# Pair 0's values by engine copies, four DMAs a pair, ranks one pair behind, softmax begun by halves, other orders at the tail

## The chip, the cores and the metric

One NeuronCore of one Trainium2 chip runs the kernel. The metric is device time in microseconds, the median of several executions. Five engines work side by side, each with its own queue of instructions that it takes strictly in order, and they meet only through semaphores: TensorE (PE; its weight loads are listed as PEld), VectorE (DVE), ScalarE (ACT), GpSimd (POOL) and SyncE (SP), which here only issues DMAs.

## The reference, cut to what matters

The input x is 32 sequences of 64 tokens of width 128, so 2048 tokens; a context of 32 x 64 rows of width 96 belongs to it. Three sublayers follow each other, each with a residual and a layer norm behind it:

```python
x = layernorm(x + attn(x, key_tokens, value_tokens))     # gelu(x K^T), l2-normalised, times V; 512 key tokens
x = layernorm(x + xattn(x, ctx, Wq, Wk, Wv, Wo, bo))     # 16 heads of 64, softmax over 64 context rows
# experts: one of 8, chosen by argmax of the router's logits
logits = x @ Wr + br; idx = argmax(logits); gate = softmax(logits)[idx]
x = layernorm(x + gate * (gelu(x @ W1[idx] + b1[idx]) @ W2[idx] + b2[idx]))
```

## The kernel before, in words

Tokens are taken in pairs of sequences: pair p is 128 tokens, NT = 16 pairs. The kernel has four stages: the first sublayer for all tokens; an opening, in which the products for the first pairs are made; a loop over pairs for cross attention, router and routing; and a loop over 23 expert tiles.

**Cross attention.** The weights are multiplied into each other beforehand (a_hi, a_lo, b_hi, b_lo), so that per head the context gives keys as wide as x, and values as wide as the output. `group(n)` (L612) makes one group of them on PE into one PSUM bank: a keys group is six matmuls (L624 to L626), a values group three (L632 to L634). A pair has four values groups; two pairs share eight keys groups. `opening` (L297) is the order of the first 20: groups 0 to 7 are keys of pairs 0 and 1, 8 to 11 values of pair 0, 12 to 15 values of pair 1, 16 to 19 keys. The banks go round (`opening_ring` of five, then `ring` of four), and PE waits in `group` until the bank's last group was copied out. ScalarE copies each group (`group_copy`, L855): keys to `kp_all`, values to `z_in`.

**Values move by DMA.** A values group comes out with the pair's two sequences on the two halves of the partitions; the attention wants the two heads of a head pair there. So SP moves `z_in` into `z_all[:, p % 3]` with eight DMAs of 128 KB (`z_apart`, L374), four after the second group and four after the fourth. There is one `z_in`: the first values copy of a pair waits (L863) until the transfers of the pair before it have landed.

**The slot of a pair.** PE's `slot(p)` (L715): router logits of p-1, ranks of p-2, `prob_transposes(p)` (L664, eight transposes in two halves, into banks 0 and 1), four keys groups (for p below 13), `attend(p)` (L674), `cross_scores(p + 2)` (L649, into banks 0 and 1 again) and four values groups of p+2, with the transpose of the normalised rows (L693) in their middle. ScalarE's `slot(p)` (L889): exponentials of p+1 (`exps`, one instruction of 128x1024), the fourth values copy, the two copies of the transposed probabilities (`prob_copy`), the keys copies, `gate_exp`, three values copies with `x2t_copy` between. VectorE's `slot(p)` (L1149): ranks of p-2 read, `choose(p - 1)` (L1113, the router's argmax), `softmax_end(p + 1)` (sum, reciprocal, normalise), the residual and statistics of p, `finish_row(p - 2)`, `norm2(p)`, and `maxes` and `subtract_max` of p+2 (L1077 and L1082, 128x1024 each). POOL makes the inverse deviation (`rstd`, L471) and scatters the finished row of p-2 into `routed_rows` in memory (L483), by the token's place in its expert's region.

**Routing.** `ranks(p)` (L699) counts on PE how many tokens before it chose the same expert; `seen_b` carries the counts from pair to pair. After pair 12, that is before pair PADDED = 13, the counts so far say where each expert's region ends (`pad_at`, L1177), and SP writes eight blocks of empty rows there (L399). The scatter of pair 13 waits for them (L480). At the end the counts give a table of tiles (L1207 to L1223), and SP loads one tile of rows at a time (L411).

**The tail.** PE ends with counts, six filler matmuls, the transposes and attention of pair 15, the routing of pairs 13 to 15 and 22 filler matmuls (L761), which compute nothing. Then the experts: transpose, hidden layer (L773), gelu on ScalarE, projection (L782), and on POOL a power and a scatter to the output (L508).

## Time and profile before

| what | value |
|---|---|
| median of 3 runs | 303.77 us (302.68 to 303.78) |
| the profiled execution | 303.21 us, its span 301.5 us |
| PE busy | 273.5 us, 91% of the span |
| DVE busy | 199.5 us, 66% |
| ACT busy | 168.2 us, 56% |
| POOL busy | 85.2 us, 28% |
| chain that ended last | PE 65%, POOL 11%, issue 9%, DVE 5%, DMA 5% |
| mean granted clock of TensorE | 0.948 |

Times in the trace count from the span's start. A busy share is a mean over stages that differ: the loop over pairs lies roughly between 66 and 226 us, the experts behind 243 us. A granted clock of 1.00 is 2.4 GHz and 0.50 is 1.2 GHz. Of an instruction the trace gives its start, its duration, and how long its engine sat idle before it and what released it.

### The profile page before, as it was taken

What the parts mean: (1) busy time and instruction counts of PE and PEld (TensorE: products, weight loads), DVE (VectorE), ACT (ScalarE), POOL (GpSimd) and SP (SyncE); (2) the same over time, 40 slices, a digit from 0 to 9 for tenths busy, and PEclk for the clock granted to TensorE, in tenths of its full rate; (3) what the DMA queues carried; (4) which work ended last, traced back from release to release, by engine and by line L of the source; (5) the groups of instructions that cost most, each with busy time, mean ns of one, the idle gap of its engine ahead of it and who ended that gap; (6) DMA issues with size and microseconds to landing.
All of it is one profiled execution on the core that took longest, in us unless ns stands there. A gap on an engine that the chain in (4) does not pass through costs nothing.

```text
span 301.5 us, 6711 instructions
## 1 busy us (share of the span) xinstructions
PE 273.5 (91%) x2147; PEld 225.1 (75%) x2147; DVE 199.5 (66%) x677; ACT 168.2 (56%) x393; POOL 85.2 (28%) x132
## 2 busy tenths in 40 slices
PE   8999999969999999999999999998983769999950
PEld 4799987569877977977887797786651259999950
DVE  2458994174757867687686687768676506888870
ACT  2895566374745844864684485476523027666630
POOL 4014634000010122022012102202211301888884
PEclk9999999957999999999999999999996859999995
DMA  3999300660336534633652553464458120222110
GB/s 104 384 401 399 61 2 2 139 139 2 86 72 136 131 81 104 162 79 82 151 120 65 117 136 80 94 142 100 112 131 229 52 54 20 73 56 64 49 35 7
DMA packets 23265, 33.58 MB, mean 111 GB/s; under 512 B 3757, under 2 KB 12847, under 8 KB 22976
## 3 DMA queue, kind: packets, MB, share of 16 engines
q1 hardware_dynamic: 21840, 30.77, 39.2%
q0 software_dynamic: 1248, 2.14, 2.3%
q8 instruction: 18, 0.29, 0.5%
q10 hardware_dynamic: 144, 0.26, 0.4%
q14 instruction: 15, 0.12, 0.1%
HBM read 11.61 MB, written 5.22 MB: 56 GB/s over the span
## 4 chain that ended last, share of the span: by engine, by line
PE 65%; POOL 11%; issue 9%; DVE 5%; DMA 5%; ACT 2%; SPq 2%; POOLq 1%; DVEq 0%; ACTq 0%
PE b L687 9%; PE b L659 8%; POOL out L508 6%; PE b L632 5%; PE b L670 5%; PE b L624 5%; PE b L626 5%; PE b L625 5%; PE b L569 5%; POOL kp_all L517 4%; PE b L634 4%; PE b L633 4%; PE b L773 2%; SPq L381 1%; DMA keyt_in<-in_keyt 1%
## 5 line engine op out<-in xcount | busy, mean ns | idle before, releaser
L865 ACT ACTIVATE z_all<-b 128x512 f32<-128x512 f32 x64 | 37.7, 593 | 62.1 <-PE b L634 54.8
L473 POOL TENSOR_TENSOR ve<-mv,eps 128x1 f32<-128x1 f32 x16 | 3.0, 186 | 145.1 <-DVE mv L1105 145.1
L624 PE MATMUL b<-ctxt_hi,a_hi 96*128 96x256 f32 x128 | 38.9, 304 | 1.4 <-ACT z_all L865 1.2
L626 PE MATMUL b<-ctxt_hi,a_lo 96*128 96x256 f32 x128 | 37.6, 293 | 0.0
L625 PE MATMUL b<-ctxt_lo,a_hi 96*128 96x256 f32 x128 | 37.5, 293 | 0.0
L861 ACT ACTIVATE kp_all<-b 128x512 f32<-128x512 f32 x64 | 35.1, 607 | 4.1 <-PE b L626 2.5
L934 ACT ACTIVATE kp_all<-b,kp_all 128x128 f32<-128x128 f32 x92 | 26.3, 370 | 14.4 <-PE b L773 14.4
L687 PE MATMUL b<-z_all,pt_sb 128*64 128x128 f32 x512 | 31.5, 276 | 1.3 <-ACT pt_sb L882 1.3
L687 PEld LDWEIGHTS b<-z_all,pt_sb 128*64 128x64 f32 x512 | 27.7, 137 | 4.0 <-ACT z_all L865 1.2
L659 PE MATMUL b<-kp_all,x1t_all 128*64 128x512 f32 x128 | 30.3, 594 | 0.0
L632 PE MATMUL b<-b_hi,ctxt_hi 96*128 96x512 f32 x64 | 28.1, 439 | 0.0
L624 PEld LDWEIGHTS b<-ctxt_hi,a_hi 96*128 96x128 f32 x128 | 25.7, 200 | 2.1 <-ACT z_all L865 1.6
L1086 DVE TENSOR_REDUCE prob_sum<-pe_sb 128x16 f32<-128x1024 f32 x16 | 19.4, 1213 | 10.9 <-ACT pe_sb L871 10.9
L508 POOL DMA_INDIRECT out<-kp_all x23 | 25.0, 1088 | 4.8 <-issue 4.8
L773 PE MATMUL b<-kp_all 128*128 128x128 f32 x184 | 26.0, 288 | 0.0
L625 PEld LDWEIGHTS b<-ctxt_lo,a_hi 96*128 96x128 f32 x128 | 25.5, 200 | 0.0
L626 PEld LDWEIGHTS b<-ctxt_hi,a_lo 96*128 96x128 f32 x128 | 25.6, 200 | 0.0
L634 PE MATMUL b<-b_hi,ctxt_lo 96*128 96x512 f32 x64 | 25.2, 394 | 0.0
L782 PE MATMUL b<-w_all,kp_all 128*128 x184 | 24.8, 279 | 0.4 <-DVE kp_all L1256 0.4
L633 PE MATMUL b<-split,ctxt_hi 96*128 96x512 f32 x64 | 25.2, 394 | 0.0
L773 PEld LDWEIGHTS b<-kp_all 128*128 128x128 f32 x184 | 24.1, 204 | 0.0
L632 PEld LDWEIGHTS b<-b_hi,ctxt_hi 96*128 96x128 f32 x64 | 12.1, 188 | 15.6 <-issue 13.0
(138 smaller groups left out, 574.8 us busy)
## 6 DMA issues: line engine op xcount, KB each, us to landing
z_all<-z_all SPq DMA_DIRECT2D x128, 128.0 KB, 2.3
ew_all<-in_experts SPq DMA_DIRECT2D x1, 2576.0 KB, 15.6
routed_rows<-pad_row SPq DMA_DIRECT2D x8, 264.0 KB, 3.0
w_all<-in_w SPq DMA_DIRECT2D x1, 2048.0 KB, 20.1
kp_all<-routed_rows SPq DMA_DIRECT2D x23, 66.0 KB, 1.9
x_in<-in_x SPq DMA_DIRECT2D x2, 512.0 KB, 5.9
x1t_all<-in_xt SPq DMA_DIRECT2D x3, 256.0 KB, 4.1
keyt_in<-in_ctxt SPq DMA_DIRECT2D x8, 96.0 KB, 3.5
```

Of the source, the lines that this page charges most:

```text
L508: g.indirect_dma_start(out=of, out_offset=bass.IndirectOffsetOnAxis(ap=token[:, u, :].bitcast(U32), axis=0), in_=ot[:, u, :], in_offset=No ...
L624: mm(half, ah, ctxt_hi[:, q, :], start=True, stop=False)
L625: mm(half, ah, ctxt_lo[:, q, :], start=False, stop=False)
L626: m = mm(half, al, ctxt_hi[:, q, :], start=False, stop=True)
L632: mm(o, hi, bh, start=True, stop=False)
L633: mm(o, hi, bl, start=False, stop=False)
L634: m = mm(o, lo, bh, start=False, stop=True)
L659: m = mm(bank[half][L * b:L * (b + 1), :].rearrange("q (h k) -> q h k", k=L), x1t_all[:, P * p + L * b:P * p + L * (b + 1)], kp_all[:, q, ...
L687: m = mm(o[L * b:L * (b + 1), :], pt_sb[:, c, L * b:L * (b + 1)], z_all[:, p % 3, b, c, :], start=(c == 0), stop=(c == HP - 1))
L773: m = mm(bank[2 + u % 2][:, P * c:P * (c + 1)], ew[:, u, P * c:P * (c + 1)], xst[:, u % 2, :], start=True, stop=True)
L861: m = a(kp_all[:, at % 2, 2 * g:2 * g + 2, :], o.rearrange("p (c t) -> p c t", t=256), ACT.Copy)
L865: m = a(z_in[:, :, 2 * g:2 * g + 2, :], o.rearrange("p (a c d) -> p a c d", a=2, c=2), ACT.Copy)
```

## The change

Pair 0's values no longer go through `z_in`: VectorE copies the first sequence's half of each group from PSUM to its place in `z_all`, ScalarE the second, two copies of 64x256 each; PE waits for both before it writes the bank again. Pairs 1 to 15 move in four DMAs of 256 KB, after the fourth group. Ranks, the reading of ranks, `finish_row` and the scatter follow one pair behind, not two; PE makes the ranks ahead of `attend`, into bank 7 (the last two pairs into bank 6). Maximum and subtraction run in two halves of eight heads, and PE's waits on them are by halves. In slot 13 ScalarE copies the probabilities ahead of the exponentials, and the counts for the padding are made there. Behind the loop ScalarE does `exps(15)` ahead of `prob_copy(14)`, POOL scatters pair 13 ahead of `rstd(15)`, VectorE and PE take the routing of pairs 14 and 15 in another order, and one filler matmul is gone.

```diff
+        def z_copy(copy, n, b, h2, *how):
+            g = order[n][2]
+            src = bank_of(n)[L * b:L * (b + 1), 256 * h2:256 * (h2 + 1)].rearrange("p (c d) -> p c d", d=D)
+            return copy(z_all[L * h2:L * (h2 + 1), 0, b, 2 * g:2 * g + 2, :], src, *how)
...
             def z_apart(p):
-                for half in range(2):
-                    sp.wait_ge(kz_ok, number[VALUES, p, 2 * half + 1] + 1)
-                    wait(sp, o2_ps, p - 2)
-                    for b in range(2):
-                        for h2 in range(2):
-                            sp.dma_start(z_all[L * h2:L * (h2 + 1), p % 3, b, 4 * half:4 * half + 4, :],
-                                         z_in[L * b:L * (b + 1), h2, 4 * half:4 * half + 4, :]
-                                         ).then_inc(z_in_ok[p % 3], 16)
+                sp.wait_ge(kz_ok, number[VALUES, p, 3] + 1)
+                wait(sp, o2_ps, p - 2)
+                for b in range(2):
+                    for h2 in range(2):
+                        sp.dma_start(z_all[L * h2:L * (h2 + 1), p % 3, b, :, :], z_in[L * b:L * (b + 1), h2, :, :]
+                                     ).then_inc(z_in_ok[p % 3], 16)
...
-            z_apart(0)
             z_apart(1)
...  POOL
             for p in range(NT - 1):
                 rstd(p)
-                if p >= 2:
-                    scatter(p - 2)
+                if p >= 1:
+                    scatter(p - 1)
             rstd(NT - 1)
-            scatter(NT - 3)
...  PE: group
                     pe.wait_ge(kz_ok, was_of(n) + 1)
+                    if order[was_of(n)][:2] == (VALUES, 0):
+                        pe.wait_ge(z_ok, order[was_of(n)][2] + 1)
...  PE: cross_scores and prob_transposes
-                wait(pe, sub_ok, p)
                 for half in range(2):
+                    if p >= 1:
+                        pe.wait_ge(sub_ok, 2 * (p - 1) + half + 1)
...
-                pe.wait_ge(sub_ok, min(p + 2, NT))
                 pe.wait_ge(pn_ok, p + 1)
                 for half in range(2):
+                    pe.wait_ge(sub_ok, 2 * min(p + 1, NT - 1) + half + 1)
...  PE: slot
                 if p >= 1:
                     router_logits(p - 1)
-                if p >= 2:
-                    ranks(p - 2)
                 prob_transposes(p)
                 for g in keys_of(p):
                     group(number[g])
+                if p >= 1:
+                    ranks(p - 1)
                 attend(p)
+                if p == PADDED:
+                    expert_counts(PADDED)
...  PE: behind the loop
-            expert_counts(PADDED)
-            fill(bank[5], 6)
+            fill(bank[5], 5)
             prob_transposes(NT - 1)
             fill(bank[5], 3)
             attend(NT - 1)
-            ranks(NT - 3)
             x2_transpose(NT - 2)
             router_logits(NT - 2)
-            pe.wait_ge(lg_ok, NT - 1)
+            ranks(NT - 2)
             x2_transpose(NT - 1)
             router_logits(NT - 1)
-            ranks(NT - 2)
             ranks(NT - 1)
...  ScalarE
+                elif at == 0:
+                    z_copy(a, n, 1, 0, ACT.Copy)
+                    m = z_copy(a, n, 1, 1, ACT.Copy)
                 else:
-                    if g == 0 and at >= 1:
+                    if g == 0 and at >= 2:
...
             def slot(p):
+                if p == PADDED:
+                    prob_copy(p)
                 exps(p + 1)
...
-                prob_copy(p)
+                if p != PADDED:
+                    prob_copy(p)
...
             group_copy(number[VALUES, NT - 1, 3])
+            exps(NT - 1)
             prob_copy(NT - 2)
-            exps(NT - 1)
+            gate_exp(NT - 3)
             prob_copy(NT - 1)
-            gate_exp(NT - 3)
...  VectorE
+            def maxes(p, half):
+                dve.wait_ge(s_ready, 2 * p + half + 1)
+                v.reduce_max(smax[:, 8 * half:8 * half + 8], s_ps[:, 8 * half:8 * half + 8, :], AX.X).then_inc(max_ok, 1)
...
+            def softmax_begin(p):
+                for half in range(2):
+                    maxes(p, half)
+                    subtract_max(p, half)
...  VectorE: slot
-                if p >= 2:
-                    read_ranks(p - 2)
                 if p >= 1:
                     choose(p - 1)
+                if p == PADDED:
+                    read_ranks(p - 1)
                 softmax_end(p + 1)
                 if p % 2 == 0 and p // 2 + 2 < CB:
                     split_ctx(p // 2 + 2)
+                if p >= 1 and p != PADDED:
+                    read_ranks(p - 1)
                 add_x1(p)
                 stats2(p)
-                if p >= 2:
-                    finish_row(p - 2)
+                if p == PADDED:
+                    dve.wait_ge(count_ps, 1)
+                    v.tensor_tensor(pad_at[:, :], rank_bank[0:1, :], region_base[0:1, :], ALU.add
+                                    ).then_inc(pad_at_ok, 1)
+                if p >= 1:
+                    finish_row(p - 1)
                 norm2(p)
-                maxes(p + 2)
-                subtract_max(p + 2)
+                softmax_begin(p + 2)
...
+            z_part(0)
+            softmax_begin(0)
+            for g in range(1, 4):
+                z_part(g)
             softmax_end(0)
-            maxes(1)
-            subtract_max(1)
+            softmax_begin(1)
```

## Rows read from the trace of the kernel before

**Rows 1.** The page's 40 slices: granted clock in tenths, then GB/s of all DMAs.

```profile
PEclk9999999957999999999999999999996859999995
GB/s 104 384 401 399 61 2 2 139 139 2 86 72 136 131 81 104 162 79 82 151 120 65 117 136 80 94 142 100 112 131 229 52 54 20 73 56 64 49 35 7
```

**Rows 2.** Windows, 100 to 120: length, busy us (instructions) by engine, clock, DMA share, GB/s.

```profile
100.00:120.00 20.00, 20.00 (x174) 16.09 (x173) 14.59 (x48) 12.15 (x27) 3.04 (x6) 1.00 0.52 119
```

**Rows 3.** Timeline, opening: start, duration, engine, line, out<-in, count, idle before.

```profile
52.61 11.90 SPq L381 DMA_DIRECT2D z_all<-z_all  x13
...
59.43 0.60 ACT L865 ACTIVATE z_all<-b 128x512 f32<-128x512 f32 x1 [4.96 <-PE b L626]
59.92 1.05 ACT L871 ACTIVATE pe_sb<-ps_sb 128x1024 f32<-128x1024 f32 x1
...
60.08 0.39 PE L624 MATMUL b<-ctxt_hi,a_hi 96*128 96x256 f32 x1 [0.73 <-ACT z_all L865]
...
61.51 0.47 PE L624 MATMUL b<-ctxt_hi,a_hi 96*128 96x256 f32 x1 [0.46 <-ACT z_all L865]
...
66.21 1.97 PE L670 MATMUL b<-ident,pn_sb 128*128 128x128 f32 x8 [1.88 <-DVE ps_sb L1082]
...
72.66 1.97 PE L687 MATMUL b<-z_all,pt_sb 128*64 128x128 f32 x32
```

**Rows 4.** Groups by line and form: count, busy us, mean ns, idle before.

```profile
L1014 DVE TENSOR_TENSOR kp_all<-kp_all 128x512 f32<-128x512 f32 x8 | 5.4, 681 | 4.3 <-ACT kp_all L820 4.3
```

**Rows 5.** Timeline, pair 12's attention to pair 13's transposes.

```profile
202.70 0.29 DVE L1099 TENSOR_TENSOR r<-b,x1b_all 128x128 f32<-128x128 f32 x1 [1.67 <-PE b L687]
...
204.85 1.22 DVE L1077 TENSOR_REDUCE smax<-b 128x16 f32<-128x1024 f32 x1
...
206.10 1.22 DVE L1082 TENSOR_TENSOR ps_sb<-b,smax 128x1024 f32<-128x1024 f32 x1
...
207.49 1.07 PE L670 MATMUL b<-ident,pn_sb 128*128 128x128 f32 x8
```

**Rows 6.** Timeline, a values DMA's issue and the next pair's first values copy.

```profile
187.72 0.54 SPq L381 DMA_DIRECT2D z_all<-z_all  x1
...
194.61 1.28 ACT L865 ACTIVATE z_all<-b 128x512 f32<-128x512 f32 x2 [3.72 <-PE b L634]
```

**Rows 7.** Windows of 0.5 us, within a pair's values transfers.

```profile
187.00:187.50 0.50, 0.50 (x6) 0.50 (x5) 0.21 (x3) 0.50 (x3) 0.00 (x0) 1.00 0.99 221
```

**Rows 8.** Timeline, tail and the first expert tiles.

```profile
214.14 1.30 ACT L865 ACTIVATE z_all<-b 128x512 f32<-128x512 f32 x2 [4.08 <-PE b L634]
...
223.73 9.07 SPq L399 DMA_DIRECT2D routed_rows<-pad_row  x8
...
227.05 0.57 POOL L475 TENSOR_TENSOR rs<-ve,minus_half 128x1 f32<-128x1 f32 x1
...
228.76 0.35 DVE L1110 TENSOR_SCALAR row<-r,mv,rs 128x128 f32<-128x128 f32 x1 [1.47 <-DMA routed_rows<-row,posi]
...
232.84 6.33 PE L531 MATMUL b<-filler 128*128 128x512 bf16 x22
...
235.83 1.02 POOL L483 DMA_INDIRECT routed_rows<-row,posi  x1 [8.21 <-DMA routed_rows<-pad_row]
...
235.92 0.17 DVE L1223 TENSOR_TENSOR row_of<-skip_n,tile_row 1x23 int32<-1x23 f32 x1
...
241.56 5.92 SPq L411 DMA_DIRECT2D kp_all<-routed_rows  x6
...
243.56 0.45 PE L766 MATMUL b<-ident,kp_all 128*128 128x128 f32 x1 [4.40 <-DMA kp_all<-routed_rows]
...
249.94 1.06 PE L773 MATMUL b<-kp_all 128*128 128x128 f32 x8
```

**Rows 9.** The chain that ended last, the last scatter's landing: start, us, what.

```profile
238.43 2.28 DMA routed_rows<-row,posi
```

More of the change, by code:

```diff
@@ L209, in build_program @@
         halves = (bank[0], bank[1])
-        o2_bank, rank_bank = bank[6][:, 0:P], bank[6][:, 400:408]
-        lg_bank = bank[7][:, 384:392]
+        o2_bank = bank[6][:, 0:P]
+        lg_bank, rank_bank = bank[7][:, 384:392], bank[7][:, 400:408]
+        last_rank_bank = bank[6][:, 400:408]
         def o2_of(p):
@@ L678, in attend @@
                     wait(pe, r2_ok, p)
-                    wait(pe, place_ok, p - 1)
                 else:
-                    pe.wait_ge(kz_ok, GROUPS)
-                pe.wait_ge(z_in_ok[p % 3], z_total(p))
+                    pe.wait_ge(kz_ok, number[VALUES, NT - 1, p - (NT - 2)] + 1)
+                if p == 0:
+                    pe.wait_ge(z_ok, 4)
+                else:
+                    pe.wait_ge(z_in_ok[p % 3], z_total(p))
                 for c in range(HP):
@@ L702, in ranks @@
                 wait(pe, seen_up, p)
-                wait(pe, r2_ok, min(p + 2, NT - 2))
                 if p == PADDED:
                     pe.wait_ge(pad_at_ok, 1)
-                o = rank_bank
+                o = rank_bank if p < NT - 2 else last_rank_bank
                 mm(o, before_b[:, :], oh_b[:, p % 2, :], start=True, stop=False)
@@ L712, in expert_counts @@
                 pe.wait_ge(seen_up, pairs)
-                mm(rank_bank, ones_b[:, :], seen_b[:, :], start=True, stop=True).then_inc(count_ps, 1)
+                o = rank_bank if pairs < NT else last_rank_bank
+                mm(o, ones_b[:, :], seen_b[:, :], start=True, stop=True).then_inc(count_ps, 1)
             def slot(p):
@@ L889, in slot @@
             def slot(p):
+                if p == PADDED:
+                    prob_copy(p)
                 exps(p + 1)
-                if p >= 1 and values_of(p - 1):
+                if p >= 1:
                     group_copy(number[values_of(p - 1)[3]])
-                prob_copy(p)
+                if p != PADDED:
+                    prob_copy(p)
                 for g in keys_of(p):
@@ L1070, in _, with z_part, heads, subtract_max @@
             norm1(NB - 1)
-            def heads(t):
-                return t[:, :].unsqueeze(2).broadcast_to([P, H, L])
-            def maxes(p):
-                dve.wait_ge(s_ready, p + 1)
-                v.reduce_max(smax[:, :], s_ps, AX.X).then_inc(max_ok, 1)
-            def subtract_max(p):
-                dve.wait_ge(max_ok, p + 1)
-                wait(dve, exp_ok, p)
-                v.tensor_tensor(ps_sb[:, :, :], s_ps, heads(smax), ALU.subtract).then_inc(sub_ok, 1)
+            def z_part(g):
+                n = number[VALUES, 0, g]
+                dve.wait_ge(kz_ps, n + 1)
+                z_copy(v.tensor_copy, n, 0, 0)
+                z_copy(v.tensor_copy, n, 0, 1).then_inc(z_ok, 1)
+            def heads(t, at, n):
+                return t[:, at:at + n].unsqueeze(2).broadcast_to([P, n, L])
+            def maxes(p, half):
+                dve.wait_ge(s_ready, 2 * p + half + 1)
+                v.reduce_max(smax[:, 8 * half:8 * half + 8], s_ps[:, 8 * half:8 * half + 8, :], AX.X).then_inc(max_ok, 1)
+            def subtract_max(p, half):
+                dve.wait_ge(max_ok, 2 * p + half + 1)
+                wait(dve, exp_ok, p)
+                v.tensor_tensor(ps_sb[:, 8 * half:8 * half + 8, :], s_ps[:, 8 * half:8 * half + 8, :],
+                                heads(smax, 8 * half, 8), ALU.subtract).then_inc(sub_ok, 1)
+            def softmax_begin(p):
+                for half in range(2):
+                    maxes(p, half)
+                    subtract_max(p, half)
             def sums(p):
@@ L1129, in read_ranks @@
                 dve.wait_ge(rank_ps, p + 1)
-                v.tensor_tensor(place[:, :], rank_bank, region_base[:, :], ALU.add).then_inc(place_ok, 1)
+                src = rank_bank if p < NT - 2 else last_rank_bank
+                v.tensor_tensor(place[:, :], src, region_base[:, :], ALU.add).then_inc(place_ok, 1)
                 v.tensor_tensor(seen_b[:, :], seen_b[:, :], oh_b[:, p % 2, :], ALU.add).then_inc(seen_up, 1)
@@ L1183, in _ @@
             stats2(NT - 1)
-            read_ranks(NT - 3)
-            finish_row(NT - 3)
+            choose(NT - 2)
             norm2(NT - 1)
-            choose(NT - 2)
-            choose(NT - 1)
             read_ranks(NT - 2)
             finish_row(NT - 2)
+            choose(NT - 1)
             read_ranks(NT - 1)
@@ L1204, in _ @@
             dve.wait_ge(seen_ok, 6)
-            counts = rank_bank[0:1, :]
+            counts = last_rank_bank[0:1, :]
             step(v.tensor_scalar(n_int[:, :], counts, float(P - 1), None, ALU.add))
```

23 lines of the change are left out of this document (10 added, 13 removed).

## The prediction

> **What bounds the kernel now.** I read the page's 40 slices first: PE's granted clock stands at 9 through the middle and falls in slices 9 and 10 and again in slices 31 to 33 [rows 1]. A window inside the long middle shows PE busy for 20.00 of 20 us [rows 2]. There only work taken from PE, or a new wait on PE, changes the time. So the change can win in the opening and at the tail.
>
> Opening, from the timeline [rows 3]. Pair 0's and pair 1's values share one buffer. SP's first values transfer starts at 52.61; ScalarE can write pair 1's first group only at 59.43, when pair 0's transfers have landed. PE, which wants that bank back, idles 0.73 and then 0.46 us, and its clock falls to the lower level (1.2 GHz). The same copy held ScalarE, so the exponentials of pair 0 and VectorE's softmax are late, and the transposes of pair 0 wait another 1.88 us, to 66.21. The attention of pair 0 starts at 72.66.
>
> Tail, from the timeline [rows 8]. SP issues the eight padding DMAs from 223.73 to 232.80; POOL's scatter of pair 13 waits for their landing and starts at 235.83. Three scatters, one landing, then the first tile load at 241.56. PE meets the experts at 243.56 with its clock down again.
>
> **Opening, new.** Group 12, pair 1's first values group, waits for no transfer, so ScalarE copies it soon after PE ends it (54.5) and runs exponential 0 directly behind (to 56.2, 1.05 us); before, it started at 59.92 [rows 3]. Then VectorE: sum 1.22, reciprocal 0.3, normalise 1.24 to 59.0, and the half-wise softmax of pair 1, priced below at 2.7, to 61.8. PE: group 16 ended at 59.35 (60.08 less 0.73). Group 17, a keys group, took from 60.08 to 61.05 (61.51 less 0.46), the last matmul's 0.28 with it, which the next group overlaps: 0.71 us from group to group. Groups 17 to 19, from 59.2 without a stop, end at 61.3. Transposes of pair 0: the first half needs the first half of pair 1's subtraction (60.4), the second needs 61.8; PE comes to them at 61.3 and 61.8. No idle worth naming, ends 62.3. Four keys groups, 2.85: attention of pair 0 at 65.2 instead of 72.66. **Term: -7.4 us**, of which some 3.1 is idle (0.73 + 0.46 + 1.88) and the rest work done at half clock.
>
> What pays for it: VectorE takes eight copies of 64x256. A 128x128 read from PSUM takes 0.29 [rows 5], a 128x512 one 0.68 [rows 4], so about 0.42 each, 3.4 us together. They lie where VectorE is idle (7.4 us before pair 0's sum); the last is done near 55.1, and PE needs that bank for group 16, not before 58. Even at 0.68 each they are done by 57.2. ScalarE's eight copies replace four: between 0.1 and 0.6 us more for each pair of copies, 0.65 us in all as I take it; the cover is ScalarE's own waits for PE. Cover gone, it would cost at most that.
>
> **Middle.** Softmax by halves: four VectorE instructions for two. The reduction and the subtraction are 1.25 apart and the second takes 1.22: 2.47 [rows 5]. Two halves of 0.68, each pair 0.71 apart, the second pair 0.60 behind: 0.71 + 0.60 + 0.71 + 0.68 = 2.7, so +0.24 us on the last half and -1.1 on the first. Before, it ends at 207.32 and PE's transposes start at 207.49: a cover of 0.17. New, the second half ends at 207.56, but its transposes start 0.47 behind the first half's and the ranks' two matmuls (0.2) are out of the way: PE comes there at 207.77. Cover 0.2: cost 0, bounds 0 and +0.1 per pair (1.3 in all) if each instruction costs 0.1 more. The ranks one pair behind: VectorE's read (0.3) moves into the 1.67 us in which it waits for the attention [rows 5]; PE's ranks need the choice, made 1.2 us after the logits, with 3.8 us of transposes and keys groups before it. In the pairs without keys groups (13, 14) that cover is gone; the choice of pair 12 is made at 208.9, when the first copied half of the probabilities (208.6) has only just come. Cost 0. POOL's scatter keeps its place, one pair fresher. Waits that PE loses never ended last.
>
> A pair moves in four DMAs: one issue is 0.54 us of SP [rows 6], 0.6 with the step to the next, so SP saves 2.4 us per pair, but nobody waits for SP there. The first half no longer starts early; all four start after the last values copy. The DMA engines are 0.99 busy at 221 GB/s [rows 7], so 1.05 MB takes 4.7 us whether cut in 8 or 4. Issue at 187.9, first bytes 1.1 later, landed 193.8; ScalarE wants the buffer at 194.61 [rows 6]. Cover 0.8. Cost 0; upper bound in the rivals.
>
> What a larger row does to a transfer from SBUF to SBUF no row shows, and the Trainium skill has a rule on it: the page DMA: Bandwidth & Descriptors, section Where 436 GB/s comes from, says that for SBUF to SBUF the fabric's 435 GB/s binds. By it one pair would move in 2.4 us. The trace disagrees for the 2 KB rows of before: 221 GB/s with the engines 0.99 busy [rows 7].
>
> **Tail, new**, in before's clock (take off 7.4 at the end). Slot 13 copies the probabilities ahead of exponential 14: copies from 208.0 to 209.1, exponential to 210.1, pair 14's last values copy to 210.6. Its transfers start then and land at 210.65 + 1.1 + 4.7 = 216.5. But pair 15's first values copy was due at 214.14 [rows 8]: ScalarE now waits 2.3 us. Four copies and one of 0.27 follow, to 218.8; SP issues pair 15 from 218.9 to 221.3 and only then the padding, although the counts are ready near 213.8. The padding takes what it took, 235.83 - 223.73 = 12.1: landed 233.4, so 2.4 earlier.
> Then a new order: POOL does the scatter of pair 13 (1.03 and 0.3 to the next) before the inverse of pair 15, which before was done at 227.6 under the padding wait. The inverse (0.2 + 0.57 and steps, 0.85) gives 235.5. From the normalisation of pair 15 (228.76) to the table of tiles (236.09) are 7.3 us [rows 8], all behind it now; 0.1 less because finishing row 14 is out of its way: table at 242.75. Before, the last scatter's landing (238.43 + 2.28 = 240.7 [rows 9]) set the first load, 0.86 behind it; now the table does: load at 243.6. **Term: +2.0.**
> The filler's 22 matmuls start after the counts, 4.1 us behind the normalisation, at 239.6. They took 6.33 us from a low clock [rows 8], so they reach to about 246, and the first rows land at 246.6. PE then meets the experts at the upper level. Before, from the first transpose (243.56) to the third tile's hidden layer (249.94) were 6.4 us, mostly at the lower one; at the upper I count 4.5. Behind that the experts' work is the same. **Term: -1.9**, and +0.3 for fillers that may overhang.
>
> **Sum.** -7.4 + 0 + 2.0 - 1.9 + 0.3 = -7.0. The profiled execution took 303.21 (span 301.5): 296.2 (span 294.5). The median of the runs is 303.77, 0.56 above it; the forecast between them is 296.4.
>
> **Rivals.**
> (a) The values DMAs become the bound. Place: ScalarE's first values copy of each pair. If 4 KB rows go slower, the landing passes 194.9 (0.8 of cover, 0.3 more to the copy for the logits) and each further us is paid 13 times. Not slower than before needs under 0.55 us past that, a transfer of 6.3 us. At two thirds of the rate (7.1 us) it is 1.2 us past: +15.6, 312.0. For it: engines already at 0.99. Against: same bytes, fewer rows.
> (b) The clock falls in the opening all the same, since small gaps sufficed before. The 10 us at the lower level then cost up to 5: 301.4. Against: the 0.73 and 0.46 gaps are gone.
> (c) The transfers move at nearly twice the rate, as the loads of the opening do (384 to 401 GB/s in slices 2 to 4 [rows 1]). Pair 14 lands at 214.2 to 214.7, ScalarE's copies are on time, padding is 1.7 us earlier and all behind it: 294.7. This is what the fabric rule of the Trainium skill gives.
> (d) The padding lands no earlier than 235.8 (bytes of pair 15 ahead of it in the engines, or slower issue): the serial chain then starts 2.4 later: 298.8. It also covers fillers that never reach the upper level.
> (e) Opening and tail as said, but the second half's subtraction is late: +1.3, 297.7, inside the main case.
>
> **Chances.** Forecast with (e) 0.57; (a) 0.08; (b) 0.12; (c) 0.10; (d) 0.13. Half a per cent, 1.5 us, is what a measurement here tells from none. Faster by more: all but (a) and a remainder in which (b) and (d) join (303.8): 0.87. Within: 0.06. Slower: 0.07. Range for 8 in 10: 294.0 to 300.6; it leaves out (a), most of (b)'s upper end and little of (c).
>
> **What would show it.** Attention 0 near 65.2 and clock level 1.00 through the opening: first term right. Transposes of a pair with an idle of a few tenths behind the subtraction: (e). A wait of ScalarE's first values copy on a transfer in every pair: (a); in the last pair alone: as forecast. POOL's wait for the padding ending near 226.0 in the new clock, the inverse of pair 15 behind it, and the first tile load near 236.2. Experts starting at level 1.00. A middle whose pairs are not 10.67 us apart would make the forecast wrong, as would an inverse of pair 15 that doesn't wait.

## The result: faster by half a per cent, not by two and a half

Twenty runs of each kernel, taken in turns, gave 302.64 us before (301.51 to 303.86) and **301.05 us** after (299.71 to 302.85); the ratio is **0.9951, 95% interval 0.9933 to 0.9969**. The forecast was 296.4, range 294.0 to 300.6: wrong, outside its range. The profiled execution after took 300.56 us (span 298.5) where that of before took 303.21 (span 301.5), so the two traces differ by 3.0 us in span, the medians by 1.6. The median of three from which the forecast started, 303.77, stood 1.1 above the median of twenty. One run each of experiments 1 and 3 below and of the kernel before beside them took over 500 us (1498.78, 538.77, 539.15): the ratios and intervals leave these out, the medians count them, which moves none by more than 0.2 us.

The page of the changed kernel, the two lines that answer to [rows 1] (granted clock by slice, then GB/s):

```profile
PEclk9999999999999999999999999999688599999995
GB/s 99 362 404 409 88 2 2 0 143 0 156 125 53 148 141 57 119 143 80 94 144 102 57 152 127 54 124 114 88 234 147 27 45 32 74 56 68 48 34 7
```

The fall of the clock in slices 9 and 10 is gone. The later one begins in slice 29, two slices earlier than it did, and ends in slice 32 instead of 33.

The timeline of the opening, which answers to [rows 3]: the eight copies by the engines, the first exponential, the transposes of pair 0.

```profile
52.13 2.36 ACT L334 ACTIVATE z_all<-b 64x256 f32<-64x256 f32 x6 [1.99 <-PE b L639]
53.05 2.59 DVE L334 COPY z_all<-b 64x256 f32<-64x256 f32 x6
...
55.49 1.06 ACT L881 ACTIVATE pe_sb<-ps_sb 128x1024 f32<-128x1024 f32 x1
...
59.26 0.68 DVE L1097 TENSOR_REDUCE smax<-b 128x8 f32<-128x512 f32 x1
...
61.49 1.22 PE L676 MATMUL b<-ident,pn_sb 128*128 128x128 f32 x8
```

The exponential starts 4.4 us earlier and the transposes 4.7, without an idle in front of them that the row would name.

From the chain that ended last (start, us, what), the attentions of pairs 0 and 12, and then the tail, which answers to [rows 8] and [rows 9]:

```profile
65.59 1.90 PE b L695 x32
...
194.16 1.90 PE b L695 x32
...
204.06 0.46 SPq L387
...
205.88 5.25 DMA z_all<-z_all
...
213.48 0.46 SPq L387
213.99 0.60 SPq L387
214.63 0.64 SPq L387
215.31 1.30 SPq L387
216.67 1.33 SPq L402
218.48 0.45 SPq L403
...
226.58 3.08 DMA routed_rows<-pad_row
229.94 1.03 POOL routed_rows L487
...
231.87 0.36 DVE row L1136
...
236.85 2.32 DMA routed_rows<-row,posi
```

This chain is the finding in one view. It runs through a transfer of pair 14's values (5.25 us from the start of the last issue), then through SyncE's four issues for pair 15, and only then to the padding. Before, the counts came last (222.61), and neither values transfer stood between them and the padding (223.73 [rows 8]). The same tail in the timeline, with the idle in front:

```profile
211.22 1.09 ACT L875 ACTIVATE z_all<-b 128x512 f32<-128x512 f32 x2 [7.00 <-DMA z_all<-z_all]
...
229.94 1.03 POOL L487 DMA_INDIRECT routed_rows<-row,posi  x1 [9.41 <-DMA routed_rows<-pad_row]
...
238.71 0.17 DVE L1252 TENSOR_TENSOR row_of<-skip_n,tile_row 1x23 int32<-1x23 f32 x1
...
240.02 5.91 SPq L415 DMA_DIRECT2D kp_all<-routed_rows  x6
...
242.02 0.30 PE L773 MATMUL b<-ident,kp_all 128*128 128x128 f32 x1
```

ScalarE is idle for 7.00 us until the landing, where it was idle for 4.08 before and waited for TensorE [rows 8]. The first tile load is at 240.02, against 241.56 before: of the 7.1 us won at attention 0, 1.5 are left here.

### The profile page after: what moved, and what is told of

Read it like the earlier page. It is cut to its first block, busy times and chain, and to the rows that moved or that the text cites. A ratio compares the mean times of both kernels' runs of the same rounds, so it can differ in the third digit from the quotient of the medians.

```text
span 298.5 us, 6685 instructions
## 1 busy us (share of the span) xinstructions
PE 270.7 (91%) x2144; PEld 222.2 (74%) x2146; DVE 207.1 (69%) x717; ACT 165.6 (55%) x397; POOL 85.2 (29%) x132
## 4 chain that ended last, share of the span: by engine, by line
PE 60%; POOL 11%; DMA 9%; issue 7%; SPq 5%; DVE 3%; ACT 3%; POOLq 1%; DVEq 0%; ACTq 0%
PE b L695 8%; PE b L665 8%; POOL out L511 6%; PE b L637 5%; PE b L572 5%; PE b L629 5%; PE b L630 5%; PE b L631 5%; POOL kp_all L520 4%; PE b L639 4%; PE b L638 4%; PE b L676 4%; DMA z_all<-z_all 4%; SPq L387 2%; SPq L402 2%
## 5 line engine op out<-in xcount | busy, mean ns | idle before, releaser
L875 ACT ACTIVATE z_all<-b 128x512 f32<-128x512 f32 x60 | 34.8, 597 | 61.4 <-DMA z_all<-z_all 36.2
L629 PE MATMUL b<-ctxt_hi,a_hi 96*128 96x256 f32 x128 | 37.4, 292 | 0.2 <-DVE split L1068 0.2
L631 PE MATMUL b<-ctxt_hi,a_lo 96*128 96x256 f32 x128 | 36.1, 282 | 0.0
L695 PE MATMUL b<-z_all,pt_sb 128*64 128x128 f32 x512 | 33.1, 285 | 0.3 <-issue 0.2
L695 PEld LDWEIGHTS b<-z_all,pt_sb 128*64 128x64 f32 x512 | 29.3, 142 | 1.3 <-issue 0.7
L629 PEld LDWEIGHTS b<-ctxt_hi,a_hi 96*128 96x128 f32 x128 | 24.2, 189 | 0.5 <-DVE split L1068 0.4
L780 PE MATMUL b<-kp_all 128*128 128x128 f32 x184 | 24.4, 276 | 0.0
L631 PEld LDWEIGHTS b<-ctxt_hi,a_lo 96*128 96x128 f32 x128 | 24.1, 189 | 0.0
L789 PEld LDWEIGHTS b<-w_all,kp_all 128*128 128x128 f32 x184 | 22.4, 192 | 1.0 <-issue 1.0
L1102 DVE TENSOR_TENSOR ps_sb<-b,smax 128x512 f32<-128x512 f32 x32 | 22.1, 691 | 1.1
```

The source lines that it names most:

```text
L629: mm(half, ah, ctxt_hi[:, q, :], start=True, stop=False)
L631: m = mm(half, al, ctxt_hi[:, q, :], start=False, stop=True)
L695: m = mm(o[L * b:L * (b + 1), :], pt_sb[:, c, L * b:L * (b + 1)], z_all[:, p % 3, b, c, :], start=(c == 0), stop=(c == HP - 1))
L789: m = mm(bank[4 + u % 2][:, 0:D], ht[:, u % 2, c, :], w2_all[:, bass.ds(e, 1), c, :], start=(c == 0), stop=(c == FC - 1))
L875: m = a(z_in[:, :, 2 * g:2 * g + 2, :], o.rearrange("p (a c d) -> p a c d", a=2, c=2), ACT.Copy)
```

## The experiments

Each of the twelve kernels was timed in five rounds beside the kernel before, whose medians were 302.67, 302.80 and 302.76 in the three batches of four. "The changed kernel" is 301.05 us throughout, from the runs above, so a difference to it of a few tenths tells nothing. In the table, ratios are to the kernel before of the same batch.

| kernel | median us | ratio, 95% interval | span |
|---|---|---|---|
| before + opening copies | 296.19 | 0.978 (0.975 to 0.981) | 293.3 |
| the same + four late DMAs | 297.38 | 0.981 (0.978 to 0.985) | 295.8 |
| changed, eight DMAs in two groups | 297.38 | 0.982 (0.980 to 0.985) | 295.1 |
| changed, eight DMAs, all late | 306.74 | 1.012 (1.010 to 1.015) | 304.0 |
| changed, inverse of pair 15 ahead | 297.35 | 0.979 (0.975 to 0.983) | 296.9 |
| changed, old ScalarE order in slot 13 | 299.60 | 0.991 (0.987 to 0.994) | 297.3 |
| changed, softmax in one piece | 300.91 | 0.994 (0.991 to 0.996) | 298.9 |
| three parts put back | 294.20 | 0.972 (0.969 to 0.974) | 292.1 |
| the same, 35 fillers | 293.31 | 0.969 (0.965 to 0.972) | 291.0 |
| three back, four padding DMAs first | 293.36 | 0.968 (0.964 to 0.971) | 291.7 |
| three back, two padding DMAs first | **290.62** | 0.959 (0.956 to 0.963) | 288.7 |
| the same, 35 fillers | 292.26 | 0.965 (0.962 to 0.969) | 289.3 |

**1. The opening copies alone**, in the kernel before.

```diff
+            elif at == 0:                       # ScalarE: half of pair 0's values
+                z_copy(a, n, 1, 0, ACT.Copy)
+                m = z_copy(a, n, 1, 1, ACT.Copy)
+            z_part(0)                            # VectorE: the other half
             maxes(0)
             subtract_max(0)
+            for g in range(1, 4):
+                z_part(g)
-            z_apart(0)                           # SyncE: no transfer for pair 0
```

> The kernel before with the opening's edit alone (pair 0's values copied by VectorE and ScalarE; everything else as before: eight DMAs a pair, full softmax instructions, old ranks, old tail). Theory T: the opening is worth its 7 us by itself and the rest of the change gives them back. Then this kernel is some 6.5 to 7.1 us faster than before (ratio 0.977 to 0.979), attention of pair 0 near 65.9 (the subtraction of pair 1 is not halved), and the tail is before's, shifted. Rival U: the time of the opening is lost again behind it whatever the tail is (the middle is bound by something that fills up, as a queue); then the gain is 1 to 3 us, as with the whole change.

296.19 us: 6.5 below the kernel before. Attention 0 starts at 65.04. The first term of the forecast (7.4) is real and nearly all of it reaches the end of the kernel; and the rest of the change, on top of it, loses 4.9.

**2. The transfers cut and issued as before**, in the changed kernel.

```diff
-                sp.wait_ge(kz_ok, number[VALUES, p, 3] + 1)
-                ... four DMAs of 256 KB
+                for half in range(2):
+                    sp.wait_ge(kz_ok, number[VALUES, p, 2 * half + 1] + 1)
+                    ... four DMAs of 128 KB
```

> The changed kernel with eight DMAs of 128 KB per pair again, four after the second values group and four after the fourth. Theory T1: the four large DMAs start late and hold SP's queue (issues of 1.3 us), so pairs 14 and 15 land late and the padding is issued some 4 us later than reckoned. Then this kernel gains 2 to 4 us over the changed one (297 to 299), the padding lands near 226.5 in the trace, and ScalarE waits for no transfer in the middle. Rival T2: the padding is bound by its own issue and bytes; then under 0.7 us change.

297.38: 3.7 below the changed kernel. ScalarE's waits for a values transfer, from the tile's view, in the changed kernel and then here (us, times):

```profile
  ACT z_all L875: 36.2, 8
```

```profile
  ACT z_all L877: 4.0, 1
```

**3. The inverse of pair 15 ahead of the waiting scatter** on GpSimd, in the changed kernel. The cut gives the order that results; the run's loop is written otherwise.

```diff
+            rstd(NT - 1)
             scatter(NT - 3)      # the one that waits for the padding
-            rstd(NT - 1)
             scatter(NT - 2)
```

> The changed kernel with POOL's old order at the tail: the inverse deviation of pair 15 before the scatter of pair 13, which waits for the padding. Theory T3: the chain from the padding's landing to the first tile load (10.1 us after, 5.7 before) has 4.4 us in it that lay under the padding wait before. Then the first tile load follows the first late scatter by 5.7 again and this kernel gains 3 us over the changed one (4.4 less up to 1.5 that the experts lose by starting at the lower clock): near 298. Rival: something else holds the first load (the scatters' landing, the table); gain under 1 us.

297.35, with the five runs that count in the ratio from 295.58 to 298.92. The last three scatters follow one another again, which in the changed kernel were 4.38 and 2.53 us apart:

```profile
231.87 1.02 POOL L487 DMA_INDIRECT routed_rows<-row,posi  x1 [4.54 <-DVE posi L1170]
233.19 0.97 POOL L487 DMA_INDIRECT routed_rows<-row,posi  x1 [0.30 <-issue]
...
237.63 5.91 SPq L415 DMA_DIRECT2D kp_all<-routed_rows  x6
```

From the first of them to the tile load are 5.76 us instead of 10.08. The first row names the positions of pair 15 (written at 231.60), but this scatter is pair 13's and needs only pair 13's, written at 221.75, and the padding, whose last issue began at 228.4 and lands 3.2 to 3.6 us behind: it still waits for the padding. The profiled execution had a stall of its own in the middle (a values copy that waited 5.39 us, attention 2 1.1 us late), which the changed kernel's can have at any pair: see below.

**4. ScalarE's old order in slot 13** (pair 13's probabilities behind pair 14's exponentials), in the changed kernel.

```diff
-                if p == PADDED:
-                    prob_copy(p)
                 exps(p + 1)
-                if p != PADDED:
-                    prob_copy(p)
+                prob_copy(p)
```

> The changed kernel with ScalarE's old order in slot 13: the exponentials of pair 14 and the last values copy ahead of the copies of the probabilities. Theory T4: the new order made pair 14's last values copy 1.7 us later and with it its transfers, ScalarE's wait of 7 us, the last values copy of pair 15 and the padding. Then the padding lands some 1.2 to 1.7 us earlier and the kernel gains 1 to 1.5 us over the changed one. Rival: the transfers are bound by the DMA engines and queue up anyway; under 0.5 us.

299.60, 1.45 below the changed kernel: pair 14's values are copied out earlier, the copy that waits for their landing starts at 209.67 instead of 211.22, and the first scatter behind the padding at 228.67 instead of 229.94.

**5. The three together**: eight DMAs in two groups, the inverse ahead, the old order in slot 13.

> The changed kernel with three parts put back to the order before at once: a pair moves in eight DMAs of 128 KB, rstd(15) stands ahead of scatter(13) on GpSimd, and ScalarE copies pair 13's probabilities behind pair 14's exponentials. Kept are the opening copies, the softmax halves, the ranks one pair behind and the early padding counts. Alone the three gave -3.6, -3.7 and -1.5 us against the changed kernel's 301.05. Theory A, they act on different links (when the padding lands: eight DMAs 226.5 instead of 229.9, ScalarE's order another 1.3; what follows it: 5.8 instead of 10.1 us from scatter(13) to the first tile load): scatter(13) at 225.3, first tile load at 231 to 232, span 290.5, time about 292.5, three and a half below the kernel before with the opening copies alone. Rival B, they overlap: as soon as the padding is early, the ranks and the last pair's chain set the first load at the 234 us that the kernel before with the opening alone shows: 295.5 to 296.5. Rival C: the cold clock of the experts comes back when the gap in front of them is short: A plus 1.9, 294.5.

294.20. The single gains add to 8.8, together they give 6.85. That lies between theory A (292.5) and rival C (294.5), near C: the tile load comes at 232.84, 0.8 later than theory A's latest, and the experts start at the lower clock, which experiment 10 prices at about 0.8. Windows of this kernel (length, busy us by engine, granted clock, DMA share, GB/s):

```profile
231.00:234.70 3.70, 0.27 (x2) 0.00 (x0) 0.00 (x0) 0.00 (x0) 0.00 (x0) 1.00 0.13 37
234.70:238.00 3.30, 2.46 (x12) 2.30 (x13) 0.00 (x0) 0.71 (x3) 0.00 (x0) 0.72 0.25 61
238.00:242.00 4.00, 4.00 (x32) 4.00 (x30) 1.28 (x5) 2.83 (x12) 0.00 (x0) 0.81 0.14 34
```

TensorE is nearly empty for 3.7 us and then works at a clock of 0.72. What remains of the change here (ranks one pair behind, counts early, halves) is worth 2.0 us over the opening copies alone; no run takes these three apart on top of this kernel.

**6. The softmax in one piece**, in the changed kernel (one maximum and one subtraction of 1024 columns for two of each of 512).

```diff
-                for half in range(2):
-                    maxes(p, half)
-                    subtract_max(p, half)
+                maxes(p, 0)                  # all 16 heads
+                subtract_max(p, 0)
```

> The changed kernel with the maximum and the subtraction of a pair in one piece of 1024 columns again, all else as changed. Theory A (my prediction): the halves are hidden behind TensorE in the middle, so undoing them costs or gives nothing there; only the first exponentials of the opening come about 0.7 us later: 301.0 to 301.8, ratio to the changed kernel 1.00. Rival B: the halves cost VectorE two more instructions' fixed time per pair, and this holds up the middle or the last pairs: undoing them gives 0.5 to 1.5 us, 299.6 to 300.6. Rival C: TensorE starts the next scores earlier through the halves and this carries 0.3 us a pair: undone it costs 3 us or more, 304.

300.91 against 301.05: no difference. The step "softmax halves: cost 0" stands. The trace has attention 0 at 65.63 instead of 65.52.

**7. Small transfers, all late**: eight DMAs of 128 KB behind the fourth group, in the changed kernel.

```diff
                 sp.wait_ge(kz_ok, number[VALUES, p, 3] + 1)
                 for b in range(2):
                     for h2 in range(2):
-                        ... one DMA of 256 KB
+                        for half in range(2):
+                            ... one DMA of 128 KB
```

> The changed kernel with a pair's values moved in eight DMAs of 128 KB, all eight issued behind the fourth group as the change does it: the late start is kept and the size is that of before. The pair of this with the eight DMAs in two groups (297.4) tells the two apart. Theory A, the size is what costs (SyncE held 1.3 us in each issue of 256 KB, and one transfer landing 4.5 us after its issue): this gains most of the 3.6, 297.4 to 298.5, the padding issues begin near 216, and the DMA waits of ScalarE are near 1 us a pair. Theory B, the late start is what costs (the bytes are bounded by the 184 to 201 GB/s that the queues move): this stays at 300.2 to 301.5, ScalarE's values copy still waits about 4 us in 8 pairs, scatter(13) stands at 229 to 230.

306.74: neither theory. It is 5.7 above the changed kernel and 9.4 above the kernel of experiment 2, which has the same eight DMAs and differs only in that four of them go out after the second group. SyncE's queue in a middle pair, here and then in the changed kernel:

```profile
139.32 5.80 SPq L388 DMA_DIRECT2D z_all<-z_all  x8
145.17 0.58 SPq L379 DMA_DIRECT2D keyt_in<-in_ctxt  x1
```

```profile
138.06 3.28 SPq L387 DMA_DIRECT2D z_all<-z_all  x4
141.39 1.06 SPq L379 DMA_DIRECT2D keyt_in<-in_ctxt  x1
```

Here ScalarE waits for a transfer ten times, 48.4 us together. So the late start is what costs, and theory B had the cause right, though its time was 301.5 at most. Given the late start, issuing is on the path, and four large DMAs are better than eight small ones: they take 3.3 us of SyncE and not 5.8. At the tail, pair 15's first issue and the first padding issue are 7.39 us apart (216.27, 223.66), in the changed kernel 5.0; attention 12 is 2.3 later than there (196.37, 194.09). My theory A had this backwards.

**8. Four padding DMAs ahead of pair 15's values**, on top of experiment 5.

```diff
             for p in range(NT - 2):
+                if p == NT - 3:
+                    sp.wait_ge(pad_at_ok, 1)
+                    pads(range(E // 2))
                 z_apart(p + 2)
...
+            pads(range(E // 2, E))
```

> As the run with three parts put back, and four of the eight padding DMAs issued ahead of pair 15's values (their positions are known at 207.5 and wait on SyncE until 214.7), four behind. Theory A, the landing of the padding ends last at the tail: it lands 2 to 3 us earlier, and the time is 1.5 to 2.5 us below the run with three parts. Rival B: pair 15's values land later by the 4.6 us of four padding issues, less the time they waited for their own data, and attention 15 is later by about 2: 1 to 2 us above the run with three parts.

293.36, 0.8 below experiment 5, between the two theories. The timeline shows the price:

```profile
214.82 0.81 PE L542 MATMUL b<-filler 128*128 128x512 bf16 x3
218.89 3.68 PE L703 MATMUL b<-z_all,pt_sb 128*64 128x128 f32 x32 [3.26 <-issue]
...
236.52 1.06 PE L788 MATMUL b<-kp_all 128*128 128x128 f32 x8
```

Attention 15 waits 3.26 us for its values and then takes 3.68 where it takes 1.97 at the upper clock. The first scatter behind the padding is 2.1 earlier than in experiment 5 (224.77, 226.90), but the two behind it now wait for pair 15's chain, and the first tile load comes at 233.25, 0.4 later than there (232.84). What this kernel gains lies behind the load: its fillers run until the first tile (235.22), and the first hidden layer, the last row above, takes 1.06 us. In experiment 5 TensorE was idle for 3.47 us in front of the first tile, and the same row is

```profile
236.01 1.80 PE L783 MATMUL b<-kp_all 128*128 128x128 f32 x8
```

so the third tile's hidden layer starts at 240.13 instead of 240.55. Theory A's earlier landing came, and rival B's later attention took back all of it and more; what is gained over experiment 5 (0.4 by the two traces, 0.8 by the medians) is the clock of the experts, which neither theory had.

**9. Opening copies and the four late DMAs**, in the kernel before: the transfer part of the change with none of the new tail orders.

```diff
-                for half in range(2):
-                    sp.wait_ge(kz_ok, number[VALUES, p, 2 * half + 1] + 1)
-                    ... four DMAs of 128 KB
+                sp.wait_ge(kz_ok, number[VALUES, p, 3] + 1)
+                ... four DMAs of 256 KB
```

> The kernel before with the opening copies and one more part of the change: a pair's values in four DMAs of 256 KB behind the fourth group. All of the tail is in the order of before, where the padding waits for its counts (known at 215.0 of the run with the opening alone, which took 296.19 us) and not for pair 15's transfers. Theory A, the late transfer costs by itself, in the middle (ScalarE's values copy waits for it in about 8 pairs) and again where pair 14's landing holds ScalarE 7 us: the same 3.7 us as in the changed kernel, 299 to 300. Theory B, it costs mainly because SyncE's queue stands between the counts and the padding in the changed order: here only the middle's 0.5 to 1.0 us and the last pairs' 1 us are lost: 297.2 to 298.2. Rival C: it is hidden, 296.2 to 296.8.

297.38, 1.2 above the opening alone: theory B in its time. Its half on the middle is not what the trace shows: from attention 0 to attention 12 are 128.0 us in both kernels. The loss is in the last pairs, where attention 15 starts at 218.28 instead of 216.05. With experiments 1 and 2 and the changed kernel this is a table of two by two (us). All four have the opening copies; the right column has, beside the tail, the halves and the ranks of the change.

| | tail of before | tail of the change |
|---|---|---|
| eight DMAs, half of them early | 296.19 | 297.38 |
| four DMAs, all late | 297.38 | 301.05 |

Each part costs 1.2 us alone, where the intervals of the table above still touch; both together cost 4.9, which is clear. ScalarE waits for a transfer five times (22.1 us) and the padding is issued at 217.57, where the opening alone has 216.09. In the changed order the same swap moves it from 214.65 to 218.48, because there SyncE reaches the padding only through pair 15's transfers, and everything behind the padding is in one chain.

**10. More fillers**, on top of experiment 5: 35 for 22, so that TensorE isn't idle before the first tile.

```diff
-            fill(bank[5], 22)
+            fill(bank[5], 35)
```

> The run with three parts put back (294.2 us), with 35 filler matmuls instead of 22 behind the last counts. There TensorE stood idle for 3.47 us before the first tile at 234.74, and the first matmuls of the experts ran at the lower clock until 239.5 (granted 0.72 and 0.81 in two windows). Theory A: without the gap the clock stays at its upper level, the four us at the lower level cost half their length, and the time is 1.5 to 2.0 us less, 292.2 to 292.7. Rival B: the experts' start is bound by the landing of the tiles and the copies behind them, and not by the matmuls' rate: no gain, 293.9 to 294.5. Rival C: the fillers end after 234.7 and push the first tile back: 13 more at 0.27 end at 234.8, so at most 0.1 to 0.5 us of loss.

293.31, 0.9 below: theory A in its sign, at half its size. By the traces the third tile's hidden layer starts 1.1 earlier (239.42, 240.55), of which 0.35 is a first tile that came earlier, so the clock's part is about 0.8. The timeline of this kernel, where experiment 5 had an idle of 3.47 in front of the first transposes:

```profile
234.39 0.30 PE L776 MATMUL b<-ident,kp_all 128*128 128x128 f32 x1 [0.52 <-DMA kp_all<-routed_rows]
...
235.68 1.06 PE L783 MATMUL b<-kp_all 128*128 128x128 f32 x8
```

The eight matmuls take 1.06 us and not 1.80. Between them the first experts still wait for tiles (0.81 us before the second one, as in experiment 5), which may be why the gain stops at half.

**11. Two padding DMAs ahead, six behind**: in experiment 8's edit, `range(2)` and `range(2, E)`.

> As the run with four padding DMAs ahead of pair 15's values (293.36 us), but with two ahead and six behind. With four, attention 15 came at 218.9 instead of 215.9, the last scatter stood ready 0.26 us before the padding landed, and the chain of attention 15 set the end. Theory A: with two the two ends meet: attention 15 at about 217, the padding landed at about 225.5, first tile load at about 232, and the time 0.5 to 1 us below the run with four, 292.4 to 292.9. Rival B: the difference between two and four is within what one can measure, 293.0 to 293.7.

**290.62** (290.23 to 290.75): 4% below the kernel before and 3.5% below the changed one, the best of all. It is 2.7 below experiment 8, more than theory A said. SyncE's queue, then TensorE and the last scatters:

```profile
206.58 1.62 SPq L401 DMA_DIRECT2D routed_rows<-pad_row  x2
208.30 5.00 SPq L388 DMA_DIRECT2D z_all<-z_all  x8
214.04 7.39 SPq L401 DMA_DIRECT2D routed_rows<-pad_row  x6
...
216.64 1.97 PE L703 MATMUL b<-z_all,pt_sb 128*64 128x128 f32 x32 [0.66 <-issue]
...
224.55 1.02 POOL L494 DMA_INDIRECT routed_rows<-row,posi  x1 [4.01 <-DVE row L1172]
...
230.32 16.80 SPq L422 DMA_DIRECT2D kp_all<-routed_rows  x11
```

Two fit into the time in which SyncE waits for pair 15's first two groups: its first values issue is at 208.30, as in experiment 5 (208.28), where four held it until 210.39. Attention 15 comes 2.25 us earlier than with four, and at the upper clock. The first tile load is at 230.32, against 233.25 with four and 232.84 with none. The first scatter names a row of VectorE as what it waited for, but that row is pair 15's; pair 13's was written at 214.7, and the last padding issue began at 221.06 with up to 3.5 us to its landing: it is the padding still, 2.35 earlier than in experiment 5. Of the 3.6 us to experiment 5 the load has 2.5; the rest lies behind it, in experts that start at the upper clock, with TensorE idle for 0.37 us in front of the first tile instead of 3.47.

**12. Both**: two ahead, and 35 fillers.

> Two padding DMAs ahead and 35 fillers together. Theory A: both act, 291 to 292 us, below each alone. Rival B: with the first tile already at 234, the fillers end after it lands and push it back: no better than the better one alone, 292.5 or more.

292.26: rival B in kind, as it is slower than experiment 11, and 0.24 below the 292.5 that it named. The first tile load is at 229.40, but the fillers run to 233.37 and the first transposes start behind them, at 233.21 in the record, where experiment 11 starts at 232.24. What helped at 234.7 hurts once the tiles come at 232. The traces show 0.6 of the 1.6 us between the two medians (the third tile's hidden layer at 237.77 instead of 237.15; the trace is of this kernel's fastest run); the rest stays open.

## Why the prediction was wrong, step by step

**Opening: right.** Attention 0 at 65.52 for 65.2 forecast, 7.1 us earlier than before instead of 7.4, with the granted clock at 1.00. Alone it gave 6.5 us in the medians. The copies cost 0.42 each on VectorE (2.59 for six), the halves 0.68 and 0.69, as estimated. For the halves that is partly luck: the 128x512 row that I took for a read of PSUM [rows 4] reads and writes SBUF. Rival (b) falls.

**Middle: half right.** Halves and ranks cost nothing (experiment 6 for the halves; the ranks were not undone alone, and for them there is only the trace). The cover of 0.8 us over the transfers isn't there: the changed kernel's first issue in a middle pair is at 138.06 and ScalarE's copy into the buffer starts at 145.01, 6.9 us behind it, where I had the landing 5.9 behind. It waits in 8 pairs; in most of them it takes the place of a wait for TensorE that was there anyway (3.7 us [rows 6], now 3.9 to 4.9). In one it broke through to TensorE, with an idle of 0.30 before the logits of the pair:

```profile
156.66 1.08 ACT L875 ACTIVATE z_all<-b 128x512 f32<-128x512 f32 x2 [4.86 <-DMA z_all<-z_all]
```

In all, attention 12 stands 6.6 us earlier than before, not 7.1: 0.5 lost. This is rival (a)'s place at a small price. In which pair it breaks through differs from run to run (pair 2 in experiment 3, at 1.1 us), which may be a part of the 3.1 us between the changed kernel's fastest and slowest run; experiments 11 and 2 have 0.5 and 0.6. It is not the whole of it, as experiment 8, without late transfers, scatters by 3.5.

**Tail: the step that failed**, in the sentence that ended "landed 233.4, so 2.4 earlier". Taken in before's clock, that is 7.1 us added to the rows of after:

- Pair 14's transfers land at 218.2, and not at 216.5. 0.5 is the middle's loss; the other 1.2 is a transfer of 7.1 us (204.06 to 211.14) where I had taken 1.1 + 4.7. The start was no worse than forecast: the DMA engines first move at 205.0, 0.9 behind the first issue. The first three windows below (columns as above) then carry 1.05 MB in 5.0 us, 211 GB/s in the mean, a small scatter of GpSimd's among them, where I had 221 from half a microsecond of [rows 7]. And a last 1.1 us with the engines at a share of 0.24 lies behind, which I had put at nothing.

```profile
205.00:206.50 1.50, 1.50 (x9) 0.39 (x5) 1.47 (x3) 0.00 (x0) 0.00 (x0) 1.00 0.89 177
206.50:208.00 1.50, 1.50 (x6) 0.95 (x6) 0.98 (x9) 0.00 (x0) 0.29 (x2) 1.00 1.01 205
208.00:210.00 2.00, 1.18 (x7) 0.94 (x7) 1.51 (x4) 0.00 (x0) 1.48 (x2) 1.00 0.92 240
210.00:211.00 1.00, 0.61 (x3) 0.18 (x1) 0.97 (x3) 0.00 (x0) 0.00 (x0) 1.00 0.24 72
```

- SyncE took 5.0 us from pair 15's first issue (213.48) to the first padding issue (218.48), where I had 2.4, four times 0.6. The last issue is held for 1.30 and the load of the padding's address behind it for 1.33 (the chain above). Term missed by 2.6.
- The padding itself took 11.5 from first issue to scatter, 0.65 less than before.

So the scatter of pair 13 starts at 237.0 in that clock, 3.6 later than forecast and 1.2 later even than before (235.83 [rows 8]). Rival (d) had named the place, and had stopped at 235.8. Behind it the forecast held in its length: 10.08 us from that scatter to the first tile load (10.2 forecast). Its last link was another one: I had the table of tiles set the load, and the chain above has the last scatter's landing (239.17), as before; the table was ready at 238.88. That the two came within 0.3 of each other is luck. That the chain behind the scatter is serial, which I had read correctly, made each of these microseconds count in full; experiment 3 takes it apart, and gains 3.7.

**Experts: right in kind, 0.4 short.** They start without an idle and at clock 1.00; first transpose to the third tile's hidden layer took 4.9 us against 6.4 (forecast 4.5). The fillers, for which 0.3 was allowed, overhung by nothing.

The sum by the two traces: 7.1 won, 0.5 lost in the middle, 5.05 lost to the first tile load where I had 2.0, 1.5 won in the experts: 3.05, and the spans differ by 3.0. Rival (c) falls: the 4 KB rows of these transfers move at 177 to 240 GB/s, 211 in the mean, little different from the 2 KB rows of before (221 [rows 7]). The rule of the Trainium skill from which that rival came (DMA: Bandwidth & Descriptors, Where 436 GB/s comes from) has the fabric's 435 GB/s as the bound of a transfer from SBUF to SBUF; this trace shows about half of it with the engines 0.89 to 1.01 busy. Each of these DMAs has 64 partitions at either end; no run moved the values over 128.

A second error was of weighing. I priced each queue by its own instructions, but didn't ask what the kernel before had by accident: with the counts coming late, the padding had nothing of pair 15 ahead of it, and with half the transfers early, only four of a pair's eight issues were left when its last group came. The change took away both.

What stays open: why SyncE is held 1.3 us at the last of four issues. An issue held as long was seen with DMAs of either size (the longest is 1.76 us in the changed kernel, 2.06 in experiment 2); no run isolated it.

## What to carry to other kernels

A transfer that starts after the last piece is ready puts its issue, its latency and its bytes behind that piece; cut it so that half starts early, and count issues by what the queue takes in a burst, not by the shortest row. When work is moved ahead on one engine, look at what stands before it in the queue that must issue it: the counts here were ready at 207.5 and their padding went out at 218.5. Two of eight padding DMAs slipped into a wait of that queue were worth 3.6 us, 2.5 of them by an earlier tile load; with four the load came no earlier, and what was gained was the experts' clock. So before a step is credited with a gain, look at the clock of the stage behind it. And a filler count is only right for one arrival time.

## What the runs showed of the hardware

- A burst of DMA issues on SyncE can cost more than single issues (0.54 us [rows 6]) add up to: 0.46, 0.60, 0.64 and then 1.30 us, and 1.33 for the register load behind it.
- Cut in four DMAs of 256 KB or eight of 128 KB, 1.05 MB from SBUF to SBUF, 64 partitions to 64, moves at about the same rate: 211 GB/s in the mean of the first three windows above (share 0.89 to 1.01), 205 and 204 in two windows of experiment 2 (share 0.89 and 0.93). The median from issue to landing of one DMA is 4.5 us for the large and 2.3 for the small ones.
- TensorE's clock: after an idle of 3.47 us the next 3.3 us were granted 0.72; after fillers up to 0.52 us before the first tile the same eight matmuls took 1.06 us instead of 1.80. After an idle of 3.26 us attention 15 took 3.68 us instead of 1.97.
